# Attention in half heads: bursts of three key slots, single-bank maxima, and the maximum carried into the query rows through memory

## The edit

The unit of work becomes a half head: one head and 512 of the 1024 queries, 32 a layer. The queries of three half heads stand in the ring. A maximum item is one matmul of 494 keys into one bank (13 overlapping chunks by 4 query tiles, 52 items for a half head). Each item has a bank of its own out of four, and VectorE reduces one or two neighbouring banks at once. The loop goes in bursts of three key tiles, 17 for a half head: three times an item (lower rows of the array) and a score (upper rows), then the weighing of the three tiles of the burst before, in column groups of 128 queries. The ninth burst has a fourth item. Maxima run 16 items ahead of the next half head. The negated maximum in two parts goes from VectorE's tile to memory by one DMA and into two query rows by a second; the identity matmuls and ScalarE's copies go. The weighed sum is taken out once for each half head. The diff, cut to its core (functions that it removes stand in the section on the kernel before):

```diff
@@ -54,64 +54,82 @@
 QRING = 3
 VW = HD + 1
 QG = 4
-QGW = TQ // QG
+QGW = HALF // QG
+DEN = TQ // QG
 KST = 3
 PSLOTS = 6
+UNITS_KEPT = 2 * PSLOTS
 EB = 3
-LAG = 2
+MB = 4
 WARM = 5
...
 NPAIR = HALF // P
...
+NM = KCH * NPAIR
+MW = 494
+AHEAD = 16
+BURST = 3
+NB = NT // BURST
+VH = 2 * H
+FULL_BURST = 8
+ROWS_GROUP = 3
+FREE_AT = (NM - AHEAD) // BURST
 K_GROUPS = [(0, 3), (3, 6), (6, 9), (9, KCH)]
 UPPER = 6
-REPEATS = [0, "q"] + list(range(1, KCH))
+REPEATS = [0, "q0", "q1"] + list(range(1, KCH))
 REPEAT_AT = {u: n for n, u in enumerate(REPEATS)}
 RING_SET = KRING + 2
 MASK_LEFT = 160
...
+def chunk_at(c):
+    return 2 * round(c * (TK - MW) / (KCH - 1) / 2)
+def burst_items(n):
+    seq = [(n + 1, j) for j in range(AHEAD, NM)] if n + 1 < VH else []
+    seq += [(n + 2, j) for j in range(AHEAD)] if n + 2 < VH else []
+    steps = []
+    for b in range(NB):
+        m = BURST + 1 if b == FULL_BURST else BURST
+        steps.append(seq[:m])
+        seq = seq[m:]
     return steps
...
+FIRST_ITEMS = [(0, j) for j in range(NM)] + [(1, j) for j in range(AHEAD)]
+BURSTS = [FIRST_ITEMS[i:i + 2] for i in range(0, len(FIRST_ITEMS), 2)] + [b for n in range(VH) for b in burst_items(n)]
+ITEMS = [item for b in BURSTS for item in b]
+ITEM_AT = {item: i for i, item in enumerate(ITEMS)}
+def item_groups():
+    out, i = [], 0
+    for burst in BURSTS:
+        left = len(burst)
+        while left:
+            two = left > 1 and i % MB != MB - 1 and ITEMS[i][0] == ITEMS[i + 1][0] and not (left == BURST + 1 and i % MB == 3)
+            out.append((i, 2 if two else 1))
+            i, left = i + out[-1][1], left - out[-1][1]
+    return out
+GROUPS = item_groups()
+GROUP_OF = {i + k: g for g, (i, m) in enumerate(GROUPS) for k in range(m)}
+def score_bursts(n):
+    return [[("score", n, BURST * b + i) for i in range(BURST)] for b in range(NB)]
...
+            return MB + SCORE_AT[unit] % EB
+        def kept(n, t):
+            at = (n * NT + t) % UNITS_KEPT
+            return probs[:, at // 2, HALF * (at % 2):HALF * (at % 2) + HALF]
...
+            def move_maxima(l, n):
+                sp.wait_ge(sem("m_low"), l * VH + n + 1)
+                off = n % QRING * HALF
+                sp.dma_start(m_rows[n % 2].rearrange("a (p q) -> q a p", q=P), m_hl[:, :, :].bitcast(F32),
+                             allow_slow_non_contiguous=True).then_inc(sem("rows_out"), 16)
+                sp.wait_ge(sem("rows_out"), 16 * (l * VH + n + 1))
+                sp.dma_start(q_ring[KR + 1:KR + 1 + PARTS, off:off + HALF].bitcast(F32), m_rows[n % 2]).then_inc(sem("rows_in"), 16)
...
             def load_heads(l):
...
+                for n in range(VH - 1):
+                    keys_left = n % 2 and n // 2 + KRING < H
                     for g, (_, c1) in enumerate(K_GROUPS):
...
+                        if g == ROWS_GROUP:
+                            move_maxima(l, n + 1)
+                        if keys_left:
+                            sp.wait_ge(sem(f"scored{l}"), SCORE_AT["score", n, min(4 * c1, NT) - 1] + 1)
+                            load_keys(l, n // 2 + KRING, g)
+                    if n + QRING < VH:
+                        sp.wait_ge(sem(f"scored{l}"), SCORE_AT["score", n, NT - 1] + 1)
...
+            def evacuate(l, n):
+                act.wait_ge(sem(f"pv_done{l}"), (n + 1) * NT)
+                if l or n:
+                    act.wait_ge(sem("o_moved"), OUT_IN * (l * VH + n))
                 A(o_raw[:, :], ps[:, 7, 0:QGW], ACT.Identity).then_inc(sem(f"o_raw{l}"), 1)
...
+            def exp_unit(l, unit):
+                _, n, t = unit
+                k, at = width(t), n * NT + t
+                if at >= UNITS_KEPT:
+                    act.wait_ge(sem(f"pv_done{l}"), at - UNITS_KEPT + 1)
                 act.wait_ge(sem(f"scored{l}"), SCORE_AT[unit] + 1)
...
             def exp_all(l):
...
+                act.wait_ge(sem(f"q_stored{l}"), 2 * 16)
+                for n in range(VH):
+                    for b, step in enumerate(score_bursts(n)):
                         for unit in step:
...
+                            exp_unit(l, unit)
+                        if n and b == 0:
+                            evacuate(l, n - 1)
+                evacuate(l, VH - 1)
+                act.wait_ge(sem(f"o_raw{l}"), VH)
+                for what in range(QG + 1, 2, -1):
...
+            def max_group(l, g):
+                i, m = GROUPS[g]
+                n, j = ITEMS[i]
+                dve.wait_ge(sem(f"mx_filled{l}"), i + m)
+                V.tensor_reduce(m_part[:, n % 2, j:j + m], ps[:, i % MB:i % MB + m, 0:MW], AX.X, ALU.max
                                 ).then_inc(sem(f"mx_done{l}"), 1)
...
+            def whole_max(l, n):
+                dve.wait_ge(sem(f"mx_done{l}"), GROUP_OF[ITEM_AT[n, NM - 1]] + 1)
+                if n:
+                    dve.wait_ge(sem("m_low"), l * VH + n)
+                V.tensor_reduce(m_neg[:, :], m_part[:, n % 2, :].rearrange("p (c q) -> p q c", q=NPAIR), AX.X, ALU.max, negate=True
+                                ).then_inc(sem("m_whole"), 1)
+            def high_max(l, n):
+                dve.wait_ge(sem("m_whole"), l * VH + n + 1)
+                if n:
+                    dve.wait_ge(sem("rows_in"), 16 * (l * VH + n))
+                V.tensor_copy(m_hl[:, 0, :], m_neg[:, :]).then_inc(sem("m_high"), 1)
+            def low_max(l, n):
+                dve.wait_ge(sem("m_high"), l * VH + n + 1)
+                V.tensor_tensor(m_hl[:, 1, :], m_neg[:, :], m_hl[:, 0, :].bitcast(F32), ALU.subtract
+                                ).then_inc(sem("m_low"), 1)
             def maxima(l):
                 dve.wait_ge(sem("constants"), 1)
...
+                for g, (i, m) in enumerate(GROUPS):
+                    n, j = ITEMS[i]
+                    max_group(l, g)
+                    if j + m == NM:
+                        whole_max(l, n)
+                    if n and g == GROUP_OF[ITEM_AT[n, 0]]:
+                        high_max(l, n - 1)
+                    if n and g == GROUP_OF[ITEM_AT[n, 0]] + 1:
+                        low_max(l, n - 1)
+                high_max(l, VH - 1)
+                low_max(l, VH - 1)
...
+                if SCORE_AT[unit] >= EB:
+                    pe.wait_ge(sem(f"exp_done{l}"), SCORE_AT[unit] - EB + 1)
+                h, half = n // 2, n % 2
+                koff, qoff = h % KRING * KW + P * t, n % QRING * HALF
+                if t == 0:
+                    pe.wait_ge(sem("rows_in"), 16 * (l * VH + n + 1))
                 if masked:
                     pe.matmul(bank, neg_i[:, :], mask_n[:, t, HALF * half:HALF * half + HALF], start=True, stop=False)
-                pe.matmul(bank, k_ring[row:row + ROWS_EXP, koff:koff + P], q_ring[row:row + ROWS_EXP, qoff:qoff + HALF],
+                pe.matmul(bank, k_ring[0:ROWS_EXP, koff:koff + P], q_ring[0:ROWS_EXP, qoff:qoff + HALF],
                           start=not masked, stop=True).then_inc(sem(f"scored{l}"), 1)
...
+            def max_item(l, item, masked, side=1):
+                n, j = item
+                i, c, p = ITEM_AT[item], j // NPAIR, j % NPAIR
+                h, half = n // 2, n % 2
+                k0, koff, qoff = chunk_at(c), h % KRING * KW + chunk_at(c), n % QRING * HALF + P * p
+                if i >= MB:
+                    pe.wait_ge(sem(f"mx_done{l}"), GROUP_OF[i - MB] + 1)
+                if l == 0 and n < 2:
                     if p == 0:
...
+                        pe.wait_ge(sem("copied_over"), max(REPEAT_AT[c], REPEAT_AT[f"q{n}"]) + 1)
+                elif j == 0:
+                    pe.wait_ge(*query_in(l, n))
+                if half == 0 and (l or h):
                     for g, (c0, _) in enumerate(K_GROUPS):
                         if c == c0 and p == 0:
                             pe.wait_ge(*key_in(l, h, g))
-                if l == 0 and h == 1 and p == 0 and c in (0, UPPER):
+                if l == 0 and n == 2 and p == 0 and c in (0, UPPER):
                     pe.wait_ge(sem("ones_set"), 4 if c else 2)
...
+            def weigh(l, n, t):
+                h = n // 2
+                if t == 0 and n:
+                    pe.wait_ge(sem(f"o_raw{l}"), n)
+                pe.wait_ge(sem(f"exp_done{l}"), SCORE_AT["score", n, t] + 1)
                 for g in range(QG):
-                    mm = pe.matmul(ps[32 * g:32 * g + VW, 7, 0:QGW], v_all[:, t, h, :], probs[:, n % PSLOTS, QGW * g:QGW * g + QGW],
+                    mm = pe.matmul(ps[32 * g:32 * g + VW, 7, 0:QGW], v_all[:, t, h, :], kept(n, t)[:, QGW * g:QGW * g + QGW],
                                    start=(t == 0), stop=(t == NT - 1))
                 mm.then_inc(sem(f"pv_done{l}"), 1)
...
+                        pe.matmul(ps[:, 7, 0:QGW], ident_f[:, :], ident_f[:, :], start=True, stop=True)
+                for n in range(VH):
+                    for b, items in enumerate(burst_items(n)):
+                        for i in range(max(BURST, len(items))):
```

(77 more changed lines are left out.)

241 lines of the change are left out of this document (73 added, 168 removed).

## The computation

```python
qh = (q @ Wq.T + bq).reshape(b, t, h, d).transpose(0, 2, 1, 3)
kh = (k @ Wk.T + bk).reshape(b, -1, h, d).transpose(0, 2, 1, 3)
vh = (v @ Wv.T + bv).reshape(b, -1, h, d).transpose(0, 2, 1, 3)
attn = jnp.einsum('bhtd,bhsd->bhts', qh, kh) * scale
attn = jax.nn.softmax(attn, axis=-1)
out = jnp.einsum('bhts,bhsd->bhtd', attn, vh)
...
x = x + jnp.tanh(g_xattn[0]) * _L0_xattn_ref(_layernorm(x, axis=-1), ctx_1024, ctx_1024, ...)
x = x + jnp.tanh(g_ffn[0]) * _L0_ffn_ref(_layernorm(x, axis=-1), ...)
x = x + jnp.tanh(g_xattn[1]) * _L1_xattn_ref(ctx_1024, ctx_1024, _layernorm(x, axis=-1), mask_Bx1xSxS2_bf1, ...)
x = x + jnp.tanh(g_ffn[1]) * _L1_ffn_ref(_layernorm(x, axis=-1), ...)
```

## Where the time went without the edit

| what | value |
|---|---|
| time, median of three runs | 2550.75 us |
| span of the profiled execution | 2547.9 us |
| TensorE, matmuls busy | 2478.7 us (97%) |
| VectorE busy | 2113.7 us (83%) |
| ScalarE busy | 1936.6 us (76%) |
| reductions to maxima, VectorE, 1664 | 1944.2 us |
| exponentials, ScalarE, 3264 | 1761.4 us |
| weighing matmuls, TensorE, 13056 records | 1010.8 us |
| share of TensorE in the chain that ended last | 92% |
| mean DMA traffic | 37 GB/s |

### One profiled run, no edit

The page is one execution under the profiler, slowest core; times in us unless marked ns, Lnnn a source line. Parts: engine busy times, 40 slices in busy tenths (PEclk is TensorE's granted clock), DMA queues, the critical chain, the costliest instruction groups (busy, mean ns, idle before and its releaser), DMA issues.

```text
span 2547.9 us, 50971 instructions
## 1 busy us (share of the span) xinstructions
PE 2478.7 (97%) x21057; PEld 944.1 (37%) x21057; DVE 2113.7 (83%) x2093; ACT 1936.6 (76%) x3561; POOL 86.2 (3%) x89
## 2 busy tenths in 40 slices
PE   9999999999999999997988999999999999999989
PEld 4433333333333333333443333333333333333343
DVE  6799999999999999724358999999999999999044
ACT  4388888888888888873321888888888888888921
POOL 4200000000000000001000000000000000000000
PEclk8799999999999999997985999999999999999989
DMA  4311111111110000021001000000000000000000
GB/s 172 114 38 40 39 40 40 39 40 39 40 40 31 29 29 30 6 101 53 4 24 50 20 30 30 30 30 30 30 30 30 30 30 30 30 30 9 2 1 9
DMA packets 38323, 93.53 MB, mean 37 GB/s; under 512 B 5604, under 2 KB 17032, under 8 KB 37832
## 3 DMA queue, kind: packets, MB, share of 16 engines
q1 hardware_dynamic: 36568, 89.87, 10.1%
q10 hardware_dynamic: 1520, 0.37, 0.1%
HBM read 73.18 MB, written 15.74 MB: 35 GB/s over the span
## 4 chain that ended last, share of the span: by engine, by line
PE 92%; DVE 6%; DMA 1%; ACT 1%; issue 0%; ACTq 0%; POOL 0%; DVEq 0%; POOLq 0%
PE ps L1177 34%; PE ps L1133 28%; PE ps L1158 15%; DVE m_part L846 5%; PE ps L1292 4%; PE ps L1300 3%; PE ps L1089 1%; PE ps L1057 1%; PE ps L1190 1%; PE ps L1123 1%; PE ps L1312 1%; DMA w_att<-in_wq 0%; ACT probs L666 0%; PE ps L1268 0%; PE ps L1098 0%
## 5 line engine op out<-in xcount | busy, mean ns | idle before, releaser
L846 DVE TENSOR_REDUCE m_part<-ps 128x2 f32<-128x1024 f32 (+1 forms) x1664 | 1944.2, 1185 | 131.3 <-PE ps L1158 115.2
L666 ACT ACTIVATE probs<-ps 128x512 f32<-128x512 f32 (+1 forms) x3264 | 1761.4, 595 | 273.3 <-PE ps L1133 159.0
L1177 PE MATMUL ps<-probs,v_all 128*9 128x256 f32 x13056 | 1010.8, 381 | 1.5 <-ACT o_raw L646 0.3
L1133 PE MATMUL ps<-q_ring,k_ring 35*128 35x512 f32 x3264 | 866.0, 497 | 0.3
L1158 PE MATMUL ps<-k_ring,q_ring 33*128 33x512 f32 (+1 forms) x3328 | 718.6, 409 | 25.6 <-DVE m_part L846 22.7
L1133 PEld LDWEIGHTS ps<-q_ring,k_ring 35*128 35x128 f32 x3264 | 344.5, 183 | 708.4 <-ACT probs L666 622.3
L1177 PEld LDWEIGHTS ps<-probs,v_all 128*9 128x9 f32 x13056 | 194.2, 88 | 572.6 <-ACT probs L666 503.3
L1158 PEld LDWEIGHTS ps<-k_ring,q_ring 33*128 33x128 f32 x3328 | 347.0, 191 | 89.5 <-DVE m_part L846 74.8
L620 ACT ACTIVATE v_all<-ps 128x512 f32<-128x512 f32 (+1 forms) x26 | 15.2, 584 | 86.1 <-PE ps L1089 86.1
L719 ACT ACTIVATE probs<-ps,b_col 128x512 f32<-128x512 f32 x32 | 20.2, 683 | 66.9 <-PE ps L1292 66.9
L876 DVE RECIPROCAL den_t<-den_t 128x256 f32<-128x256 f32 x2 | 3.5, 1753 | 78.2 <-DMA o_t<-o_raw 78.2
(11 more groups left out here) (145 smaller groups left out, 641.6 us busy)
## 6 DMA issues: line engine op xcount, KB each, us to landing
k_ring<-k_parts SPq DMA_DIRECT2D x372, 96.0 KB
k_ring<-k_parts SPq DMA_DIRECT2D x124, 112.2 KB
big<-in_mask_t SPq DMA_DIRECT2D x10, 640.0 KB, 11.8
k_parts<-k_ring SPq DMA_DIRECT2D x12, 512.0 KB, 3.1
k_parts<-big SPq DMA_DIRECT2D x12, 512.0 KB, 3.1
q_ring<-q_parts SPq DMA_DIRECT2D x120, 32.0 KB
big<-in_w SPq DMA_DIRECT2D x1, 2048.0 KB, 9.5
ctx_t<-in_w SPq DMA_DIRECT2D x1, 2048.0 KB, 9.4
```

The lines of the kernel that those rows point to most:

```text
L666: A(probs[0:k, n % PSLOTS, HALF * half:HALF * half + HALF], ps[0:k, e_bank(unit), :], ACT.Exp, scale=SCALE).then_inc(sem(f"exp_done{l}"), 1)
L846: V.tensor_reduce(m_part[:, h % 2, :, p, c], mx(n % 2)[:, :, 0:chunk_w[c]], AX.X, ALU.max).then_inc(sem(f"mx_done{l}"), 1)
L1133: pe.matmul(bank, k_ring[row:row + ROWS_EXP, koff:koff + P], q_ring[row:row + ROWS_EXP, qoff:qoff + HALF], start=not masked, stop=True).th ...
L1177: mm = pe.matmul(ps[32 * g:32 * g + VW, 7, 0:QGW], v_all[:, t, h, :], probs[:, n % PSLOTS, QGW * g:QGW * g + QGW], start=(t == 0), stop=(t ...
```

## On the chip

Run time went up by 49.5%.

The changed kernel takes 3820.8 us, the median of four runs (3802.4 to 3841.9), where the kernel before took 2550.6: a ratio of 1.495 (95% interval 1.489 to 1.502). It is slower by half, and the page names the reason in one line.

What follows compares the result with a forecast made beforehand. VectorE was taken to bound the steady loop at 33.0 us a half head. Heads at +32 a layer gave 2 x 32 - 35 - 17 = +12, less some 7 for transposes: 2555 us, range 2505 to 2615.

Steps and rivals of the forecast that it cites:

- the path of the maxima: Maxima sent through memory before the next half head: about four bursts, 7 us, to hide in.
- The rival named: Steady loop: VectorE runs without waits at 32.3 us a half head, 42 us less, giving 2513 us; chance of faster 0.29.
- a near tie: Whole kernel: 2555 us predicted, with chance 0.36 of landing within 1% of the kernel before.
- The side on which the time came out: Whole kernel slower than before: chance 0.35, upper end of the range 2615 us.
- The loop itself: Steady stretch: VectorE sets the pace, its 34 reductions taking 32.1 us a half head, plus about 0.5 for small ones.
- A half head: Steady stretch: 33.0 us for each half head with small waits, against 31.9 before.
- TensorE's burst: Steady loop: 3 x 0.34 + 0.76 = 1.78 us, less than VectorE's 1.86 us.
- The ends shrink: Start and end of each layer's attention: first stretch saves about 35 us in the second layer, 17 in the first.
- From the first maximum matmul to the first score: First stretch of a layer: 60 double units become 34 pairs, saving about 35 us in second layer, 17 in first.
- The stretch without maxima: End of a layer's attention, bound by ScalarE: from 102 to 51 exponentials, 27.5 us in the layer's sum.
- The transposes: Identity matmuls that brought maxima to the query rows: removing them saves some 7 us in the sum.

## Afterwards

### Why the prediction was wrong

The main cause: TensorE goes idle for a few microseconds at the start of a half head, and its clock falls to 0.50 and stays there for nearly all of the rest of the layer's attention. The idle comes from the way of the maxima through memory. With the four identity matmuls and ScalarE's copy put back in the changed kernel, and nothing else, it took 2522.8 us instead of 3820.8. From the start of the second half head to that of the last, 30 in each layer, a half head took 32.1 and 32.0 us there (126.9 to 1090.7 us and 1398.0 to 2357.7), and 52.7 and 52.3 in the changed kernel (145.9 to 1727.4 and 2052.8 to 3622.6). That is 1228 us more for sixty half heads, of 1287 between the two profiled executions.

Either part of this way is enough by itself. With its first transfer made of 128 pieces of 32 bytes the changed kernel still took 3659.2 us: there the clock fell behind waits for the maxima of 2.16 and 1.85 us. With the transposes put back and a transfer of 1024 pieces of 4 bytes beside them that nothing waits for, it took 3737.1 us: there the pieces held up ScalarE, VectorE and TensorE.

- **The step that failed** was the path of the maxima. The prediction gave it "about four bursts, 7 us, to hide in" and let that be enough, without a duration from any row. At full clock 8.6 us were there, and the path took 13.7: 12.2 for the transfer of 1024 pieces of 4 bytes, and 1.5 for the second. The trace of before had no transfer of such pieces, so it gave no price for it, and a step without a price should have been a rival with a chance.
- **What a wait costs** was not seen either. The waits for the maxima add up to 93.9 us in the changed kernel; with the maxima 28 items ahead they were 2.9 us and the kernel still took 3717.4. The other nine tenths are the clock. With a filling of idle matmuls ahead of each wait but a layer's first it took 3052.5 us at a mean clock of 0.938. And the kernel before, with two waits put in, 34.2 us together, lost 529 us. The rows for this were at hand: the first stretch of the second layer ran at 0.50 before the change, with TensorE 75% busy.
- **The rival named** (2513 us, VectorE without waits) lay on the faster side, since a near tie was forecast. The side on which the time came out had no mechanism, and the upper bound of 2615 us was far below it.
- **The loop itself was judged rightly in kind.** VectorE was said to set the pace, with 34 reductions of pairs and singles that take 32.1 us together. With the transposes back VectorE is busy with its reductions for 99.2 of 100 us, at 1.183 us a pair and 0.661 a single, and 18 pairs and 16 singles are 31.9 us. A half head was mis-sized: 33.0 us were forecast for small waits, 31.9 were measured, as long as half of a head before (160 scores in 100 us then, too). TensorE's burst, forecast at 1.78 us, took 1.67 where nothing was waited for, the three weighings 0.78 of it.
- **The ends shrink** as forecast in sign. With the transposes put back, at an equal steady pace and with one more half head at it in each layer, the kernel gained 1.2% (0.5 to 1.8%). From the first maximum matmul to the first score the second layer took 51.0 us against 79.6 before, 29 less where 35 were forecast; the first layer 67.7 against 85.5, 18 less where 17 were. The stretch without maxima fell from 67.6 to 40.8 us in the second layer, 27 less where 28.5 were forecast, but only from 80.5 to 69.2 in the first, which also computes the next layer's keys there.
- **The transposes** were taken for 7 us in the sum. Put back, they take 2.0 us of matmul time in 100 and 43.6 in the whole kernel, but in a loop where VectorE sets the pace, and with them the kernel is faster than before: going through memory had little to win.

The Trainium skill describes the fall in "TensorE: Matmul & The Clock Gate", section "HAM oscillation — how this bites in real kernels": in a loop that waits for DMA between short groups of matmuls the clock drops at each wait, and the page's remedy is to put more matmuls between two waits. This trace agrees with the fall (5.14 us of waiting, then 0.50). In the page's loop the drop is paid anew at each wait, while here one was paid for until the end of the layer.

The Trainium skill's "DMA: Bandwidth & Descriptors", section "Rules for kernel authors", says that a non-contiguous last dimension becomes one descriptor per element, and to rearrange it. The packets agree: 68,144 more under 512 bytes for 64 transfers of 1024 elements.

### What to carry to other kernels

Where TensorE runs a long loop at full clock, a wait isn't priced by its length: look for any place where it may stand for a microsecond or two (idles of 1.67, 1.85 and 2.16 us came with a fall here), and for what the rest of the loop costs at 0.50. Keep a short value exchange on the engines, where four small matmuls and a copy took 0.7 and 0.6 us for each half head, rather than send it through a DMA queue that also carries large transfers; if it must go, the runs suggest long pieces, ahead of the bulk, and more slack than its slowest landing; the three together were not tried. And undo the parts of a large change one by one before it is given up: without its way through memory, this one is 1.2% faster than what it replaced.

### What the runs showed of the hardware

- The clock fell within an idle of 5.14 us in the changed kernel, behind idles of 2.16 and 1.85 us with the first transfer in pieces of 32 bytes, and within one of 1.67 us with the small pieces that nobody waits for. The length alone doesn't decide: with idle matmuls ahead of the waits, an idle of 2.26 us (to 976.21 us) left it at 1.00, and in the second layer of the kernel with the small pieces that nobody waits for it fell after a thin stretch with no gap over 0.72 us.
- At 0.50, TensorE came back in neither the loop of bursts nor the old one, though matmul records filled 95 to 100% of the time: some 1570 us in the changed kernel, some 1230 in the kernel before with waits put in. Matmuls that compute nothing did raise it, in all these kernels at the start of each layer's loop, and in the kernel with fillings at the half heads. In the changed kernel it came back once by itself within a half head, at about 2855 us, and fell again at the next start (windows of the changed kernel: stretch, length; busy us and instructions of PE, PEld, DVE, ACT, POOL; clock; DMA share; GB/s). Why it rose there isn't settled:

```profile
2852.00:2856.00 4.00, 4.00 (x52) 2.25 (x54) 2.47 (x4) 2.60 (x6) 0.00 (x0) 0.53 0.14 55
2856.00:2860.00 4.00, 4.00 (x74) 2.44 (x68) 3.67 (x6) 3.21 (x7) 0.00 (x0) 1.00 0.15 56
...
2888.00:2892.00 4.00, 3.39 (x31) 2.06 (x33) 1.76 (x2) 1.85 (x4) 0.00 (x0) 0.50 0.09 33
```

- A transfer of 1024 pieces of 4 bytes takes 9 to 15 us (the first of a kernel, behind other traffic, 23.8), and 4 KB in 128 pieces of 32 bytes 1.4 us where nothing is ahead of it. While the small pieces move, engines stand with work ready: TensorE's gaps in issue are 96.7 us ahead of the loop's matmuls with the waits filled, and 1.0 us in the whole kernel with the transposes and no such transfers.
- DMA packets that bring instructions are slowed by the small pieces. From 110 us on, none of 352 took more than 1.8 us with the transposes put back, and none more than 1.5 with pieces of 32 bytes. In the changed kernel 50 of 352 took more than 2 us, up to 5.5, and with the small pieces that nobody waits for 32 of 352, up to 5.7. All of these began within 12 us of the issue of such a transfer. That late instructions are what stops the engines fits this; that their signals to each other come late isn't ruled out.
